# Scores of the first group of four batches taken straight from fp32 q and k, and new orders of work on every engine

## The edit

For group 0 alone, q is written in fp32 into a zeroed buffer with one block of columns for each head, in which only that head's 32 rows are set (two heads by ACT, two by DVE), k is copied whole, and a batch's scores are four fp32 products of 128 x 128, one a head. The halves of q and k of this group, their moves by DMA and the wait for them go; the counts of later waits shift by one group. One memset of k_head moves from DVE to GpSimd, and one for the new q buffer comes on DVE. In all the lists of all engines the order is new: among others, the fp32r products of a turn stand in three runs, with no other kind of matmul inside a run, and were in six; the idle matmuls stand at other places and are fewer (25 for 37).

```diff
@@ -138,6 +138,8 @@
         mean_w = sb("mean_w", [D, D])
         wg_c = sb("wg_c", [D, D])
         wide = (wide0, wide1)
+        q_first = wide1[:, 0:HEADS * T].rearrange("p (h t) -> p h t", h=HEADS)
+        k_first = wide0[:, 0:T]
 
 
...
         xg_ld = [sem(f"xg_ld{i}") for i in range(2)]
         q_laid, k_laid = sem("q_laid"), sem("k_laid")
         bufs_set, next_bufs_set = sem("bufs_set"), sem("next_bufs_set")
-        BUFS_SET = 2 + 2 * V_PARTS
+        BUFS_SET = 1 + 2 * V_PARTS
+        first_set = sem("first_set")
         adj_loaded, wqkv_loaded, rows_loaded, w_l1_loaded, mlp1_loaded, rest_loaded = map(sem, (
             "adj_loaded", "wqkv_loaded", "rows_loaded", "w_l1_loaded", "mlp1_loaded", "rest_loaded"))
...
                                pattern=[[-1, N]], channel_multiplier=1).then_inc(pool_setup, 1)
-            pool.memset(k_head[:, 0, 1].rearrange("p h b n -> p (h b n)").bitcast(F32), 0.0).then_inc(bufs_set, 1)
+            pool.memset(k_head[:, 0].rearrange("p a h b n -> p (a h b n)").bitcast(F32), 0.0).then_inc(bufs_set, 1)
 
...
 
         def set_up_vector(dve):
 
-            dve.memset(k_head[:, 0, 0].rearrange("p h b n -> p (h b n)").bitcast(F32), 0.0).then_inc(bufs_set, 1)
+            dve.memset(q_first.rearrange("p h t -> p (h t)"), 0.0).then_inc(first_set, 1)
 
...
 
         CLOCK_DRAIN, CLOCK_BN = 2, 5
 
-        CLOCK_GAPS = {("values", 0): (YB, 14), ("queries", 1): (YB, 4), ("attend", 0): (ZB, 4), ("anorm_t", 0): (ZB, 5),
+        CLOCK_GAPS = {("scores", 0): (YB, 6), ("transpose", 0): (ZB, 4), ("anorm_t", 0): (ZB, 5),
                       ("transpose", 3): (YB, 5), ("transpose", 5): (YB, 5)}
         Q_MOVES, K_MOVES = 4, 2 * HEADS
         HALF = D // 2
...
         TURN_PE = (
-            ("queries", 1), ("scores", 0), ("transpose", -1), ("aggregate", -9), ("scores", 1), ("attend", -2),
-            ("scores", 2), ("keys", 1), ("mix", -9), ("transpose", 0), ("attend", -1), ("scores", 3),
-            ("aggregate", -8), ("hidden", -4), ("transpose", 1), ("aggregate", -7), ("mix", -8), ("values", 1),
-            ("attend", 0), ("aggregate", -6), ("transpose", 2), ("mix", -7), ("neighbours", -3), ("attend", 1),
-            ("mix", -6))
+            ("scores", -1), ("aggregate", -11), ("hidden", -5), ("aggregate", -10), ("mix", -12), ("transpose", -3),
+            ("values", 0), ("attend", -4), ("scores", 0), ("aggregate", -9), ("transpose", -2), ("mix", -11),
+            ("attend", -3), ("neighbours", -4), ("mix", -10), ("transpose", -1), ("mix", -9), ("attend", -2),
+            ("queries", 1), ("keys", 1), ("scores", 1), ("aggregate", -8), ("attend", -1), ("transpose", 0),
+            ("scores", 2))
         TURN_ACT = (
-            ("q_full", 1), ("probs_high", -1), ("sums_out", -9), ("exp", 0), ("q_high", 1), ("x1_high_0", -2),
-            ("k_high", 1), ("probs_high", 0), ("x1_high_1", -2), ("exp", 1), ("sums_out", -8),
-            ("hidden_out_0", -4), ("hidden_out_1", -4), ("probs_high", 1), ("sums_out", -7), ("exp", 2),
-            ("x2_apply", -3), ("sums_out", -6), ("v_first", 1), ("probs_high", 2), ("exp", 3), ("v_second", 1),
-            ("agg_high", -3))
+            ("k_high", 0), ("sums_out", -12), ("q_full", 0), ("exp", -3), ("probs_high", -4), ("sums_out", -11),
+            ("hidden_out_0", -5), ("hidden_out_1", -5), ("exp", -2), ("probs_high", -3), ("sums_out", -10),
+            ("x2_apply", -4), ("v_first", 0), ("probs_high", -2), ("exp", -1), ("sums_out", -9), ("x1_high_0", -2),
+            ("x1_high_1", -2), ("agg_high", -4), ("probs_high", -1), ("exp", 0), ("v_second", 0), ("q_high", 1))
...
         FILL_PE = (
-            ("keys", 0), ("queries", 0), ("values", 0), ("keys", 1), ("queries", 1), ("scores", 0), ("scores", 1),
-            ("values", 1), ("scores", 2), ("transpose", 0), ("anorm_t", 0), ("scores", 3), ("attend", 0),
-            ("transpose", 1), ("queries", 2), ("keys", 2), ("row_bias", 0), ("transpose", 2), ("attend", 1),
...
+            ("keys", 0), ("queries", 0), ("scores", 0), ("values", 0), ("scores", 1), ("keys", 1), ("queries", 1),
+            ("scores", 2), ("transpose", 0), ("values", 1), ("anorm_t", 0), ("attend", 0), ("transpose", 1),
+            ("scores", 3), ("queries", 2), ("keys", 2), ("transpose", 2), ("attend", 1), ("scores", 4),
...
         FILL_ACT = (
-            ("k_high", 0), ("weights_high", 0), ("q_high", 0), ("lay_keys", 0), ("lay_queries", 0), ("v_first", 0),
-            ("q_high", 1), ("q_full", 1), ("k_high", 1), ("exp", 0), ("v_second", 0), ("v_first", 1),
...
+            ("k_high", 0), ("weights_high", 0), ("q_high", 0), ("v_first", 0), ("exp", 0), ("v_second", 0),
+            ("q_high", 1), ("k_high", 1), ("q_full", 1), ("probs_high", 0), ("exp", 1), ("v_first", 1), ("exp", 2),
...
         FILL_DVE = (
-            ("clear_keys", 0), ("k_low", 0), ("q_low", 0), ("weights_low", 0), ("mask", 0), ("v_left", 0),
-            ("degrees", 0), ("max", 0), ("max", 1), ("k_low", 1), ("scale_adjacency", 0), ("max", 2),
...
+            ("clear_keys", 0), ("mask", 0), ("q_low", 0), ("weights_low", 0), ("degrees", 0), ("max", 0),
+            ("v_left", 0), ("max", 1), ("k_low", 1), ("scale_adjacency", 0), ("max", 2), ("probs_low", 0),
...
         FILL_POOL = (
-            ("xt_high", 1), ("xt_low", 1), ("split_adjacency", 0), ("q_low", 1), ("degree_power", 0),
-            ("xt_high", 2), ("v_third", 0), ("xt_low", 2), ("v_third", 1), ("q_low", 2), ("xt_high", 3),
...
+            ("xt_high", 1), ("split_adjacency", 0), ("xt_low", 1), ("degree_power", 0), ("v_third", 0), ("q_low", 1),
+            ("xt_high", 2), ("xt_low", 2), ("late_split", 0), ("v_third", 1), ("xt_high", 3), ("q_low", 2),
...
         DRAIN_PE = (
-            ("scores", 56), ("aggregate", 47), ("transpose", 55), ("scores", 57), ("queries", 15), ("attend", 54),
-            ("keys", 15), ("mix", 47), ("transpose", 56), ("scores", 58), ("aggregate", 48), ("scores", 59),
...
+            ("scores", 55), ("aggregate", 45), ("hidden", 9), ("aggregate", 46), ("mix", 44), ("transpose", 53),
+            ("values", 14), ("attend", 52), ("scores", 56), ("transpose", 54), ("aggregate", 47), ("mix", 45),
...
-                        if group == 0:
-                            sp.wait_ge(bufs_set, BUFS_SET)
-                        else:
-                            sp.wait_ge(next_bufs_set, 1)
-
-                        need(sp, score_mm, (group - 1) * GB)
-                        need(sp, q_hi_done, group + 1)
-                        lay_queries(sp, par, 0)
                         if group:
+                            if group == 1:
+                                sp.wait_ge(next_bufs_set, 1)
+                            else:
+                                sp.wait_ge(bufs_set, BUFS_SET)
+                            need(sp, score_mm, (group - 1) * GB)
+                            need(sp, q_hi_done, group + 1)
+                            lay_queries(sp, par, 0)
                             need(sp, k_hi_done, group + 1)
                             lay_keys(sp, par, both=False)
                             need(sp, q_lo_done, group + 1)
                             lay_queries(sp, par, 1)
-                        need(sp, k_lo_done, group + 1)
-                        lay_keys(sp, par, both=True)
+                            need(sp, k_lo_done, group)
+                            lay_keys(sp, par, both=True)
                         if group + 2 < G:
                             need(sp, v_mm, group + 1)
...
 
                     group, slot = divmod(b, GB)
                     par = group % 2
+                    if group == 0:
+                        if slot == 0:
+                            need(pe, k_hi_done, 1)
+                            need(pe, q_hi_done, 1)
+                            need(pe, q_lo_done, 1)
+                        need(pe, score_max, b - 1)
+                        for h in range(HEADS):
+                            mm = pe.matmul((S0, S1)[b % 2][:, h * N:(h + 1) * N], q_first[:, h, slot * N:(slot + 1) * N],
+                                           k_first[:, slot * N:(slot + 1) * N], start=True, stop=True)
+                        mm.then_inc(score_mm, 1)
+                        return
                     if slot == 0:
-                        need(pe, q_laid, (group + 1) * 16 * Q_MOVES)
-                        need(pe, k_laid, (group + 1) * 16 * K_MOVES)
+                        need(pe, q_laid, group * 16 * Q_MOVES)
+                        need(pe, k_laid, group * 16 * K_MOVES)
                     need(pe, score_max, b - 1)
                     for pair in range(HEADS // 2):
                         heads = slice(2 * pair, 2 * pair + 2)
...
                     need(pe, k_hi_done, group)
-                    need(pe, k_lo_done, group)
+                    need(pe, k_lo_done, group - 1)
                     need(pe, g_lo, group - 4)
```

(119 more changed lines are left out.)

109 lines of the change are left out of this document (24 added, 85 removed), and 37 rows, old and new, of tables (DRAIN_ACT, DRAIN_DVE, DRAIN_POOL, FILL_POOL).

## The computation

```python
x = _layernorm(x + _L0_gnn_ref(x, L0_gnn_W, adj), axis=-1)
x = _layernorm(x + _L1_gnn_ref(x, L1_gnn_W, adj, L1_gnn_bias), axis=-1)
x = _layernorm(x + _L2_gnn_ref(x, adj, ...), axis=-1)
x = _layernorm(x + _L3_gnn_ref(x, adj, ...), axis=-1)

def _L0_gnn_ref(h, W, adj):          # H = 4 heads, HEAD_DIM = 32
    qkv = (h @ W).reshape(Bn, Nn, 3, H, HEAD_DIM).transpose(2, 0, 3, 1, 4)
    q, k, v = (qkv[0], qkv[1], qkv[2])
    mask = jnp.where(adj == 0, -jnp.inf, 0.0)
    scores = jnp.einsum('bhid,bhjd->bhij', q, k) / np.sqrt(HEAD_DIM) + mask
    attn = jax.nn.softmax(scores, axis=-1)
    out = jnp.einsum('bhij,bhjd->bhid', attn, v)
    return out.transpose(0, 2, 1, 3).reshape(Bn, Nn, OUT_DIM)
```

## Baseline

| what | value |
|---|---|
| median of 3 runs | 368.37 us (366.39 to 368.79) |
| the profiled execution's own time | 367.59 us |
| its span, slowest core | 365.9 us (cores 362.7 to 365.9) |
| PE busy | 347.4 us, 95% |
| ACT, DVE, POOL busy | 303.0 us, 293.1 us, 229.6 us |
| granted TensorE clock, mean of cores | 0.990 to 0.999 |
| chain that ended last | PE 82%, ACT 6%, DVE 5%, issue 3%, DMA 1% |

### Profiler output for the unedited kernel

The page is one execution under the profiler, slowest core; times in us unless marked ns, Lnnn a source line. Parts: engine busy times, 40 slices in busy tenths (PEclk is TensorE's granted clock), DMA queues, the critical chain, the costliest instruction groups (busy, mean ns, idle before and its releaser), DMA issues.

```text
span 365.9 us, 9493 instructions; the slowest of 8 cores (362.7 to 365.9 us)
## 1 busy us (share of the span) xinstructions
PE 347.4 (95%) x2809; PEld 295.2 (81%) x2809; DVE 293.1 (80%) x1417; ACT 303.0 (83%) x761; POOL 229.6 (63%) x368
## 2 busy tenths in 40 slices
PE   8899989999999999999999999899989998999994
PEld 3576868999999999988999998889774447668994
DVE  7479889899899999998999999988585446447766
ACT  2278988899999999999999999985879965567774
POOL 5237898879888878979788896889620003700132
PEclk9989999999999999999999999999999999999999
DMA  3868675262654634636346354300005000000001
GB/s 93 206 147 224 157 179 141 66 166 46 158 128 114 168 87 118 157 83 166 90 116 146 108 126 97 77 2 2 3 2 229 0 0 2 0 3 1 0 2 57
DMA packets 20132, 33.53 MB, mean 92 GB/s; under 512 B 4209, under 2 KB 5618, under 8 KB 19954
## 3 DMA queue, kind: packets, MB, share of 16 engines
q1 hardware_dynamic: 19586, 32.22, 34.9%
q10 hardware_dynamic: 496, 0.72, 0.8%
HBM read 11.43 MB, written 0.52 MB: 33 GB/s over the span
## 4 chain that ended last, share of the span: by engine, by line
PE 82%; ACT 6%; DVE 5%; issue 3%; DMA 1%; POOL 1%; SPq 1%; POOLq 0%; DVEq 0%; ACTq 0%
PE bank L1235 19%; PE bank L1262 11%; PE bank L1336 9%; PE bank L1271 8%; PE bank L655 8%; PE bank L873 6%; PE bank L1303 5%; PE bank L1375 4%; PE bank L889 3%; PE bank L95 3%; PE bank L1288 3%; PE bank L1285 2%; ACT work_a L1469 1%; PE bank L1286 1%; DMA k_head<-k_parts 1%
## 5 line engine op out<-in xcount | busy, mean ns | idle before, releaser
L1477 ACT ACTIVATE work_a<-work_a 128x128 f32<-128x128 f32 x256 | 81.8, 403 | 1.8 <-DVE work_a L1642 1.8
L1642 DVE CUSTOM_DVE_ANT_0 work_a<-bank,mask 128x128 f32<-128x128 f32 x256 | 58.2, 287 | 4.2 <-issue 4.1
L1262 PE MATMUL bank<-w_l,work_a 128*128 128x128 f32 x384 | 53.6, 278 | 0.0
L1262 PEld LDWEIGHTS bank<-w_l,work_a 128*128 128x128 f32 x384 | 49.3, 191 | 1.2 <-ACT work_a L1438 0.2
L1336 PE MATMUL bank<-k_head,q_pairs 128*128 128x256 f32 x256 | 44.2, 297 | 3.3 <-issue 1.9
L1432 ACT ACTIVATE probs_hi<-bank 128x512 f16<-128x512 f32 x64 | 38.5, 602 | 8.7 <-PE bank L1271 8.5
L1564 DVE SCALAR_TENSOR_TENSOR probs_lo<-bank,probs_hi 128x512 f16<-128x512 f32 x64 | 43.6, 681 | 1.1 <-ACT probs_hi L1432 1.0
L1336 PEld LDWEIGHTS bank<-k_head,q_pairs 128*128 128x128 f32 x256 | 36.0, 191 | 6.5 <-issue 4.1
L1271 PE MATMUL bank<-ident,work_a 128*128 128x128 f32 x256 | 39.2, 276 | 2.0 <-DVE probs_lo L1564 1.2
L1271 PEld LDWEIGHTS bank<-ident,work_a 128*128 128x128 f32 x256 | 30.0, 141 | 6.3 <-issue 2.6
L1740 POOL TENSOR_TENSOR work_a<-work_a,neg_half_wide 128x4 f32<-128x4 f32 (+1 forms) x34 | 33.2, 978 | 2.7
(11 more groups left out here) (200 smaller groups left out, 1008.3 us busy)
## 6 DMA issues: line engine op xcount, KB each, us to landing
k_head<-k_parts SPq DMA_DIRECT2D x64, 128.0 KB, 2.4
q_pairs<-q_parts SPq DMA_DIRECT2D x62, 128.0 KB, 2.3
work_a<-in_xt SPq DMA_DIRECT2D x16, 256.0 KB, 3.4
work_a<-in_x SPq DMA_DIRECT2D x16, 256.0 KB, 3.2
k_head<-k_parts SPq DMA_DIRECT2D x60, 64.0 KB, 2.0
lstm_w<-in_lstm_w SPq DMA_DIRECT2D x1, 2048.0 KB, 8.2
out<-fin SPq DMA_DIRECT2D x2, 192.0 KB, 1.9
k_head<-k_parts ACTq DMA_DIRECT2D x4, 64.0 KB, 2.9
```

The lines of the kernel that those rows point to most:

```text
L1262: mm = pe.matmul(z_bank(y)[:, b * D:(b + 1) * D], agg3[:, b % 2, k * N:(k + 1) * N], w_l1[:, k, :], start=(k == 0), stop=(k == 2))
L1477: e = act.activation(scores[:, b % 2, cols], scores[:, b % 2, cols], ACT.Exp, bias=neg_max[:, b % 2, h:h + 1], scale=-1.0)
L1642: op = dve.tensor_tensor_reduce(scores[:, b % 2, cols], (S0, S1)[b % 2][:, cols], mask[:], -1.0, 3.0e38, ALU.add, ALU.min, neg_max[:, b % ...
```

## Measured

The edit cost 14.2% of the run time.

The changed kernel takes 419.43 us (median of 4 runs, 417.92 to 422.19) against 367.51 us for the kernel before (median of 4 runs, the three of the table above and one more, 366.39 to 368.79): ratio 1.142, 95% interval 1.134 to 1.150. It is 52 us slower where a gain of 5.5 us was forecast. Ratios leave out runs in which half of the chip's cores ran longer at a lower granted clock.

The account below looks back on a forecast made before the run. The prediction took the wait for the first scores to bound the start and TensorE the later stretch, with ACT and DVE right behind. From 368.4 us it took 3.5 us (start) and 2 us (turns): 362.9 us, range 359.5 to 367.5.

Parts of the forecast that it names:

- the sum: Whole kernel: 368.4 us less 3.5 us at the start and 2 us in the turns gives 362.9 us.
- the drain: End of the kernel: other orders but the same work on a busy TensorE, counted as nothing.
- the strongest way to the other side: In the turns, longer fp32r runs starve ACT, which stops TensorE, 0.5 us a turn; 370 us; slower by over 1%: 0.07.
- The start: Group 0: without halves and moves, first scores near 10 us, first maximum some 5 us earlier; 3.5 us gained at the end.
- The turns: Nine turns: three fewer entries into fp32r runs each, 0.08 us an entry, 2.2 us; counted as 2 us in all.
- The fp32r runs as rival: In the turns, longer fp32r runs hold back transposes and attends, starving ACT, then TensorE; 370 us; slower by over 1%: 0.07.

## Review

### Why the prediction was wrong

**The cause of the 52 us.** Each group's first scores wait for twelve small DMAs that lay out q and k. They are issued one after another on one queue, about 0.64 us each; from the end of the keys product to the scores it takes 10.2 us. The old order of TensorE put the scores late enough behind the products (in the kernel before they run at 141.89 us, 3.3 us behind the last issue, with no wait; from 80 to 240 us it waits for them 1.6 us in all). The new order leaves 7.7 us of work there, so TensorE waits for about 3 us in every turn, and in seven of nine turns it then runs for about 3 us at half the clock. The turn grew from about 15 us to some 19 us. In the profiles TensorE's idle time ahead of the score products rose from 3.3 to 39.1 us, and its busy time by 12.2 us with as many matmuls. With the moves and their waits left out from group 5 on, and every list as in the change, the kernel took 373.5 us against 370.1 us beside it: 93% of the loss went with this chain, though that run is also free of the moves' traffic. With nothing left out, and only the first scores of each group put about 4 us of work later in the turn (and their maximum on DVE with them), it took 390.1 us; behind the turns, where that run keeps the order of the change, the wait was still there, 8.2 us in two pieces. The parts of the loss were sized too, against 370.8 us for the kernel before on that chip: idle matmuls that hold the clock through the wait brought the changed kernel to 409.5 us, so the clock is about 13 us of the loss and the wait most of the rest; four moves fewer a group, which leaves out a part of the scores' sum, brought it to 400.3 us.

**The step that failed: the waits of the new order, which the sum put at nothing.** The sum had 2 us of gain for the turns and nothing for the drain; measured from group to group, ten distances cost 42 us more than before, and what lies behind them 6.5 us more. As the strongest way to the other side, the prediction saw the longer fp32r runs holding back transposes and so starving ACT, at 0.5 us a turn, and it gave slower by over 1% a chance of 0.07. It took the new order as the same work in another sequence and priced only the entries into fp32r runs. (Its 370 us for that danger are not all priced either: 0.5 us over nine turns brings 362.9 us to 367.4 us, and the rest has no row.) The prediction did not follow the one chain in the turn that leaves the compute engines: products, copies, moves, scores. The rows for that were in the trace of before: a queue that issues moves from 130.93 to 138.59 us in a turn of 14.8 us, and scores 3.3 us behind it. In the diff, the distance between ("keys", 1) and the next group's first scores went from 19 entries of the list to 14, and from 11.3 us of work (130.60 to 141.89 us) to 7.7 us. The Trainium skill's page DMA: Bandwidth & Descriptors, section "Issuing engines are not separate DMA queues", calls the issue time of a DMA "usually small relative to the DMA itself". For one move the trace agrees, about 0.6 us against 2.3 us from issue to landing; for twelve in a row it is 7.7 us of the 10.2 us, and the measurement decides.

**The start: right about the first scores, wrong about what follows.** The prediction had the first scores near 10 us and the first maximum some 5 us earlier; they came at 9.16 us and at 11.87 us for 17.02 us. It counted 3.5 us for the end. With the new first group alone and the old orders the kernel gained 1 us (ratio 0.997, 0.995 to 0.999). The second group's products, halves and twelve moves stayed, and it hardly came forward: its moves begin at 15.22 us for 16.30 us and its scores at 25.69 us for 27.19 us. By the fourth group the lead is gone, with moves at 41.01 us for 40.32 us. That the second group is what held the first one's gain back is read from these times and was not tested.

**The turns: the saving, read for one product, was not there for the turn.** The prediction took 0.08 us for each entry into an fp32r run from one pair of rows of before, three entries and nine turns. When the moves and the wait for them were left out, the turn was 14.96 us, for 14.87 us before, and not 14.6 us. ACT, which the prediction had seen at 98% of a stretch, was busy 118.33 of 120 us in that run (116.54 before). That ACT's fullness is what ate the saving is likely and was not tested; that a turn did not get shorter is measured.

**The fp32r runs as rival.** TensorE did not starve for lack of probabilities in the changed lists: without the moves it was busy 119.24 of 120 us. So the danger that the prediction named is not the one that struck.

### What to carry to other kernels

When the order of a software pipeline changes, take every pair of producer and consumer that is joined by DMAs, add up copy, issue one by one and landing, and compare it with the work that the new order leaves between them; a move count times its issue time is part of that sum. A full engine with a chain that just fits (here scores 3.3 us behind the last issue, where scores that wait start 1.8 to 2.2 us behind it) tells that the old order was paying for the chain, and that a tidier order can lose more than it saves. A head start for the first group is worth what it brings forward for the second.

### What the runs showed of the hardware

- Nine waits of TensorE of 2.3 to 3.8 us, one in each turn, brought the granted clock to 0.50 for about 3 us seven times. The fall did not go by the length of the wait: one of 2.46 us had it before its end, one of 3.06 us over 1 us behind it, and one of 3.00 us had none. Twelve idle matmuls in the wait held the clock at 1.00. The Trainium skill's page TensorE: Matmul & The Clock Gate, section "What's actually happening", says that being throttled is the default state and that activity is what lifts it. The trace agrees in that each of these falls came with a wait, and none with the idle matmuls in it.
- Twelve moves of 64 or 128 KB took 0.52 to 0.67 us each to issue on one queue with nothing else on it, 7.7 us in all, and 2.0 to 2.8 us from issue to landing.
